# Graph-layer stack on one core: how far ahead the blocks of the adjacency matrix are transposed

## The chip, the cores and the metric

The kernel runs on one core of one Trainium2 chip. The metric is the device time of one execution in microseconds (us), lower is better. The adjacency matrix is 105 MB, far more than the core's on-chip memory (SBUF), so it is streamed from HBM, and a transposed copy is written back and streamed again.

## The reference, cut to what matters

`x` is 5120 x 64, `adj` is 5120 x 5120, all in float32. Four layers follow each other, each with a layer norm and a ReLU before it and its result added to `x`. The first needs both `adj.T` and `adj`; the other four products need `adj` alone.

```
e = mix(h)                     # small products with 64x64 weights
h = adj @ (adj.T @ e)          # layer 0, then layer norm
x = x + adj @ h                # layer 1
T1 = adj @ h; T2 = 2 adj @ T1 - h; T3 = 2 adj @ T2 - T1   # layer 2
out = relu(d * ((adj + I) @ h) * d)                       # layer 3, d = degree ** -0.5
```

## The kernel before, in words

TensorE (PE) contracts over the partitions of its operands. `adj` as it lies in HBM serves for `adj.T @ e`; for `adj @ v` its blocks have to be transposed first. The kernel therefore has two stages.

**Stage one (the groups, 61 to 581 us)** goes once over `adj` by groups of columns. There are NG = 7 groups, g = 0 to 6, of 768 columns (CHUNKS = 6 chunks of 128), the last of 512 (4 chunks). A group's columns lie in SBUF as ten row blocks, `raw[m]`, m = 0 to 9, of 512 rows each (1536 KB; 1024 KB in the last group). There is one `raw` for all groups: block m of group g + 1 is loaded over block m of group g.

While group g is worked on, `group(g)` runs over UNITS = 10 units, u = 0 to 9. A unit is half of the chunks of a pair of row blocks. For each u, TensorE does, in this order:

1. `turn_unit`: transposes a unit that comes later (the unit named `following`), 24 transposes from `raw` into the four PSUM banks `turned` (L492). ScalarE (ACT) copies each bank to `staged` (L677), a ring of STAGED = 3 units.
2. `multiply`: this unit's product for `adj @ t`, from `staged` (L466), which needs the unit to be copied already.
3. `products_for_t(g + 1, u - 1)`: row block u - 1 of the next group, for `adj.T @ e` (L477). It waits until `raw[u - 1]` of group g + 1 has landed.

At u = 0 the list is another: first `products_for_t(g, 9)`, the last block of the group's own `adj.T @ e`; then the transposes, in two parts with the turning of its result around them (L531); then the multiply, and no step 3. In this document the ten rounds of `group(g)` are called rounds 0 to 9. VectorE (DVE) sums the rows of each block (L810) and adds up `h` (L851). In the last group VectorE, ScalarE and GpSimd (POOL) also do the end of layer 0, five row pairs one after another.

The ring `staged` has three units and units 0, 1 and 2 of group 0 are transposed early, ahead of round 0 (TURN_EARLY).

SyncE (SP) issues all large DMAs on one queue, in an order written out by hand. `store(g, u)` writes a copied unit to `adj_t` in HBM (L413), `load_next(g, m)` fetches block m of the next group (L420). A pair of blocks is free for loading only when both of its units have been transposed:

```
def load_next(g, m):
    sp.wait_ge(chunk_turned, chunk_no(g, m // 2 * 2 + 1, chunks(g)))
    sp.wait_ge(deg_summed, SUM_NO[g, m])
...
for u in range(UNITS):
    if u % 2 == 0:
        store(g, u)
    else:
        load_next(g, u - 1)
        store(g, u)
        load_next(g, u)
```

So for each odd unit u the queue gets three transfers in a row: load of block u - 1, store of unit u, load of block u. In the last group the place of the loads is taken by the first tiles for stage two (L425).

**Stage two (the passes, 581 us to the end)** reads the transposed copy in 100 tiles of 1024 KB a pass for five passes, with some tiles serving two passes (304 loads in all), into a ring of 15 slots (`over_wide`, `over_last`, and `staged`, L425), and multiplies each (L466). A slot is loaded again when its tile has been used.

Of the kernel before, what the change touches and what calls it, by code (L numbers as in the profile page):

```python
# [160 lines left out]
def gnn_stack(nc, x_d, adj_d, wu_d, du_d, pu_d, wi_d, di_d, pi_d, gam_d, bet_d, w2_d, b2_d, w3_d, b3_d, out_d):  # L161
    plan = Plan()
    ctx = ExitStack()
    with ctx:
# [124 lines left out]
        FEATURES = [R, E, C2, C1, R]  # L289

        UNITS = 2 * ROWS
        AHEAD = 2
        END_V = 2 * ROWS + 6
        LN_START = [("start", m) for m in range(NB)]
        LN_H = []
# [31 lines left out]
        def chunks(g):  # L327

            return CHUNKS_LAST if g == NG - 1 else CHUNKS

        def chunk_no(g, u, i):

            return g * (UNITS * CHUNKS) + u * chunks(g) + i
# [9 lines left out]
        def staged_of(g, u):  # L343

            i = unit_no(g, u) % STAGED
            return staged[:, i * UNIT_WORDS:i * UNIT_WORDS + chunks(g) * B]
# [114 lines left out]
        def _(pe):  # L461
            def multiply(v, t, tile, count, bank, start, stop):

                for c in range(count):
                    for h in range(2):
                        last = nc.tensor.matmul(bank[h * D:(h + 1) * D, :], v[:, t + c, :],  # L466
                                                tile[:, (2 * c + h) * B:(2 * c + h + 1) * B],
                                                start=start and c == 0, stop=stop and c == count - 1)
                return last

            def products_for_t(g, m):

                pe.wait_ge(raw_in[m], g * 16 + 16)
                columns = chunks(g) * P // 2
                for a in range(SUB):
                    for h in range(2):
                        last = nc.tensor.matmul(t_acc[h * D:(h + 1) * D, 0:columns], E[:, m * SUB + a, :],  # L477
                                                raw_of(g, m)[:, a, h * columns:(h + 1) * columns],
                                                start=(m == 0 and a == 0), stop=(m == NB - 1 and a == SUB - 1))
                if m == NB - 1:  # L480
                    last.then_inc(t_done, 1)

            def turn_unit(g, u, some):

                for i in some:
                    q = chunk_no(g, u, i)
                    if q >= TURN_BANKS:
                        pe.wait_ge(chunk_copied, q - (TURN_BANKS - 1))
                    c, h = u % 2 * (chunks(g) // 2) + i // 2, i % 2
                    for a in range(SUB):  # L490
                        b, sub = divmod(2 * a + h, SUB)
                        last = nc.tensor.transpose(turned[q % TURN_BANKS][:, a * P:(a + 1) * P],  # L492
                                                   raw_of(g, u // 2 * 2 + b)[:, sub, c * P:(c + 1) * P], ident[:, :])
                    last.then_inc(chunk_turned, 1)
# [32 lines left out]
            def turn_t(g):  # L527

                pe.wait_ge(t_copied, g + 1)
                for b in range(chunks(g) // 2):  # L530
                    last = nc.tensor.transpose(t_rows[:, b * P:(b + 1) * P], t_t[:, b * P:(b + 1) * P], ident[:, :])  # L531
                last.then_inc(t_turned, 1)

            def end_of_layer(v):

                m = (v - 2) // 2
                if v % 2 == 0 and 0 <= m < ROWS:
                    pe.wait_ge(h_added, (NG - 1) * ROWS + m + 1)
                    if m >= 2:
                        pe.wait_ge(squared, LN_NO["h", m - 2] + 1)  # L540
                    for a in range(SUB):
                        last = nc.tensor.matmul(aux[m % 2][:, a * P:(a + 1) * P], h_acc[:, m, a * P:(a + 1) * P],  # L542
                                                centring[:, :], start=True, stop=True)
                    last.then_inc(h_rows, 1)
                if v == 2 * ROWS + 2:
                    pe.wait_ge(squared, LN_NO["h", ROWS - 1] + 1)

            def group(g):
                for u in range(UNITS):
                    following = (g, u + AHEAD) if u + AHEAD < UNITS else (g + 1, u + AHEAD - UNITS)  # L550
                    turns = following[0] < NG and following not in [(0, early) for early in TURN_EARLY.values()]
                    if u == 0 and g > 0:
                        products_for_t(g, NB - 1)
                    if turns:
                        turn_unit(*following, range(TURN_BANKS))
                    if u == 0:
                        turn_t(g)
                    if turns:
                        turn_unit(*following, range(TURN_BANKS, chunks(following[0])))
                    if u == 0:  # L560
                        pe.wait_ge(t_ready, g + 1)
                    pe.wait_ge(chunk_copied, chunk_no(g, u, chunks(g)))
                    pair = g * ROWS + u // 2
                    if u % 2 == 0 and pair >= 2:
                        pe.wait_ge(h_added, pair - 1)
                    multiply(t_cur, u % 2 * (chunks(g) // 2), staged_of(g, u), chunks(g) // 2, acc[pair % 2],
                             u % 2 == 0, u % 2 == 1).then_inc(used, 1)
                    if g + 1 < NG and u >= 1:
                        products_for_t(g + 1, u - 1)
                    if g + 1 == NG:  # L570
                        end_of_layer(u)

            pe.wait_ge(e_ready, NB)
            for g in range(NG):
                group(g)

            def open_wait(group):

                before = plan.bank_before[group]
                if before and before[0] == "own":  # L580
                    pe.wait_ge(y_saved, plan.row_no[before[1:]] + 1)
                elif before:
                    pe.wait_ge(part_saved, plan.part_no[before[1:]] + 1)
# [70 lines left out]
        def _(act):  # L654
# [14 lines left out]
            def copy_unit(g, u, some):  # L669
                for i in some:  # L670
                    q = chunk_no(g, u, i)
                    act.wait_ge(chunk_turned, q + 1)
                    if i == 0 and unit_no(g, u) >= STAGED:
                        sem_before, count = stored_by(g, u)
                        act.wait_ge(sem_before, count - 16)
                        act.wait_ge(used, unit_no(g, u) - STAGED + 1)
                    nc.scalar.activation(staged_of(g, u)[:, i * B:(i + 1) * B], turned[q % TURN_BANKS][:, :], ACT.Copy) \  # L677
                        .then_inc(chunk_copied, 1)
# [23 lines left out]
            def copy_t(g):  # L702
                act.wait_ge(t_done, g + 1)
                if g > 0:
                    act.wait_ge(t_turned, g)
                columns = chunks(g) * P // 2
                nc.scalar.activation(t_t[:, 0:columns], t_acc[:, 0:columns], ACT.Copy).then_inc(t_copied, 1)

            def take_t(g):
                act.wait_ge(t_turned, g + 1)  # L710
                if g > 0:
                    act.wait_ge(used, g * UNITS)
                half = chunks(g) // 2
                nc.scalar.activation(t_cur[:, 0:2 * half, :].rearrange("p (h b) d -> p b h d", h=2),  # L714
                                     t_rows[:, 0:half * P].rearrange("p (b h d) -> p b h d", b=half, h=2), ACT.Copy) \
                    .then_inc(t_ready, 1)
# [15 lines left out]

            def group(g):
                for u in range(UNITS):
                    following = (g, u + AHEAD) if u + AHEAD < UNITS else (g + 1, u + AHEAD - UNITS)
                    turns = following[0] < NG and following not in [(0, early) for early in TURN_EARLY.values()]
                    if u == 0:
                        copy_t(g)
                    if turns:
                        copy_unit(*following, range(TURN_BANKS))  # L740
                    if u == 0:
                        take_t(g)
                    if turns:
                        copy_unit(*following, range(TURN_BANKS, chunks(following[0])))
                    if g + 1 == NG:
                        end_of_layer(u)

            for g in range(NG):
                group(g)
# [283 lines left out]
```

## Time and profile before

| | |
|---|---|
| median of 3 runs | 1506.08 us (1505.76 to 1507.82) |
| profiled execution, its own time | 1505.76 us |
| its span, first to last instruction | 1503.9 us |
| TensorE busy | 1468.5 us, 98% of the span |
| DMA read and written | 425 MB and 106 MB, 353 GB/s over the span |
| granted TensorE clock, mean | 0.997 of 2.4 GHz |

The span begins with the first instruction and ends with the last; the time of an execution is some 1.9 us more. All stretches below are given in microseconds from the span's start. A DMA's "landing" is the time from its issue on the queue to the end of its last part.

### The profile page before, as it was taken

How to read it: one execution, taken by the hardware profiler on the slowest of the kernel's cores; microseconds unless marked ns; L12 is line 12 of the kernel's file. 1: busy time of each engine (PE TensorE's matmuls, PEld its weight loads, DVE VectorE, ACT ScalarE, POOL GpSimd, SP SyncE). 2: the span in 40 equal slices, each digit the busy share in tenths (PEclk: the TensorE clock that was granted, in tenths of full speed). 3: DMA queues.
4: the chain of work that ended last, by engine and by line, in shares of the span. 5: the costliest groups of instructions: out<-in, count | busy, mean ns of one | idle time of the engine just before them, and what ended most of it. 6: DMA issues, size and time to landing. Idle time of an engine off the chain costs nothing.

```text
span 1503.9 us, 17963 instructions
## 1 busy us (share of the span) xinstructions
PE 1468.5 (98%) x7901; PEld 628.6 (42%) x7901; DVE 377.2 (25%) x383; ACT 256.9 (17%) x510; POOL 84.4 (6%) x67
## 2 busy tenths in 40 slices
PE   6999999999999998999999999999999999999996
PEld 4555555555555653333333333333333333333331
DVE  5683543443443424110110200000000011110210
ACT  3334334344344352000000000000000000000000
POOL 2300000000000017200000000000000000000000
PEclk9999999999999999999999999999999999999999
DMA  9899999999999999999998777979797845598997
GB/s 325 337 415 414 400 392 389 387 386 399 377 396 361 358 396 423 420 421 421 420 420 316 297 280 294 411 292 356 291 319 269 305 172 226 233 398 336 394 420 303
DMA packets 103217, 532.66 MB, mean 354 GB/s; under 512 B 19388, under 2 KB 19428, under 8 KB 55268
## 3 DMA queue, kind: packets, MB, share of 16 engines
q1 hardware_dynamic: 96052, 529.84, 89.8%
q10 hardware_dynamic: 7088, 1.67, 0.5%
q8 instruction: 63, 1.03, 0.3%
q14 instruction: 14, 0.11, 0.0%
HBM read 425.32 MB, written 106.17 MB: 353 GB/s over the span
## 4 chain that ended last, share of the span: by engine, by line
PE 92%; DMA 6%; DVE 1%; POOL 1%; ACT 0%; issue 0%; ACTq 0%; POOLq 0%; DVEq 0%
PE acc L466 34%; PE turned L466 31%; PE turned L492 12%; PE t_acc L477 12%; DMA over_last<-adj_t 6%; PE t_acc L607 1%; DMA w_in<-in_L_gnn_W_i_dram 0%; PE turned L633 0%; PE turned L639 0%; PE acc L518 0%; PE t_rows L617 0%; PE t_acc L542 0%; POOL rstd L982 0%; PE t_rows L531 0%; ACT staged L677 0%
## 5 line engine op out<-in xcount | busy, mean ns | idle before, releaser
L677 ACT ACTIVATE staged<-turned 128x512 f32<-128x512 f32 x400 | 204.2, 615 | 268.5 <-PE turned L492 268.0
L810 DVE TENSOR_REDUCE deg_part<-raw 128x4 f32<-128x3072 f32 (+1 forms) x70 | 220.1, 3192 | 0.0
L492 PE MATMUL turned<-ident,raw 128*128 128x128 f32 x1600 | 190.7, 275 | 0.0
L492 PEld LDWEIGHTS turned<-ident,raw 128*128 128x128 f32 x1600 | 173.8, 140 | 40.3 <-issue 38.7
L466 PE MATMUL acc<-staged,t_cur 128*64 128x512 f32 x800 | 186.9, 601 | 1.6 <-ACT t_cur L714 1.5
L477 PE MATMUL t_acc<-raw,E 128*64 128x384 f32 (+1 forms) x1120 | 184.2, 473 | 0.0
L466 PE MATMUL turned<-over_last,C 128*64 128x512 f32 x680 | 153.5, 593 | 0.0
L466 PE MATMUL turned<-over_last,R 128*64 128x512 f32 x568 | 130.8, 595 | 4.8 <-DMA over_last<-adj_t 4.8
L477 PEld LDWEIGHTS t_acc<-raw,E 128*64 128x64 f32 x1120 | 79.7, 138 | 103.9 <-issue 97.9
L982 POOL TENSOR_TENSOR rstd<-rstd,minus_half 128x8 f32<-128x8 f32 (+1 forms) x30 | 43.8, 1461 | 1300.6 <-DVE rstd L801 1300.6
L466 PE MATMUL acc<-over_last,R 128*64 128x512 f32 x504 | 114.5, 596 | 0.4 <-DMA over_last<-adj_t 0.4
L466 PEld LDWEIGHTS acc<-staged,t_cur 128*64 128x64 f32 x800 | 51.2, 136 | 88.5 <-issue 75.0
L466 PEld LDWEIGHTS turned<-over_last,C 128*64 128x64 f32 x680 | 48.1, 137 | 93.8 <-issue 93.7
L851 DVE TENSOR_TENSOR h_acc<-acc,h_acc 128x512 f32<-128x512 f32 x30 | 20.7, 691 | 253.2 <-PE acc L466 253.2
L466 PE MATMUL acc<-over_last,C 128*64 128x512 f32 x360 | 81.5, 593 | 0.0
L466 PE MATMUL turned<-over_last,E 128*64 128x512 f32 x336 | 77.8, 594 | 0.0
L466 PEld LDWEIGHTS turned<-over_last,R 128*64 128x64 f32 x568 | 39.2, 137 | 85.4 <-issue 71.6
L956 DVE TENSOR_TENSOR staged<-turned,part 128x512 f32<-128x512 f32 x11 | 7.6, 691 | 251.9 <-PE turned L466 213.5
L466 PEld LDWEIGHTS acc<-over_last,R 128*64 128x64 f32 x504 | 35.2, 138 | 70.0 <-issue 68.0
L757 ACT ACTIVATE part<-turned 128x512 f32<-128x512 f32 x12 | 7.2, 597 | 326.9 <-PE turned L466 326.9
L466 PE MATMUL turned<-staged,R 128*64 128x512 f32 x240 | 55.0, 596 | 2.6 <-DMA staged<-adj_t 2.6
L466 PE MATMUL turned<-staged,C 128*64 128x512 f32 x248 | 57.4, 593 | 0.0
(125 smaller groups left out, 760.7 us busy)
## 6 DMA issues: line engine op xcount, KB each, us to landing
over_last<-adj_t SPq DMA_DIRECT2D x203, 1024.0 KB, 12.1
raw<-in_adj_dram SPq DMA_DIRECT2D x60, 1536.0 KB, 16.1
adj_t<-staged SPq DMA_DIRECT2D x60, 1536.0 KB, 13.3
staged<-adj_t SPq DMA_DIRECT2D x80, 1024.0 KB, 11.0
over_wide<-adj_t SPq DMA_DIRECT2D x21, 1024.0 KB, 10.8
raw<-in_adj_dram SPq DMA_DIRECT2D x10, 1024.0 KB, 11.3
adj_t<-staged SPq DMA_DIRECT2D x10, 1024.0 KB, 9.8
out_dram<-sq ACTq DMA_DIRECT2D x5, 256.0 KB, 30.2
```

Source lines behind the costliest of these rows:

```text
L466: last = nc.tensor.matmul(bank[h * D:(h + 1) * D, :], v[:, t + c, :], tile[:, (2 * c + h) * B:(2 * c + h + 1) * B], start=start and c == 0 ...
L477: last = nc.tensor.matmul(t_acc[h * D:(h + 1) * D, 0:columns], E[:, m * SUB + a, :], raw_of(g, m)[:, a, h * columns:(h + 1) * columns], st ...
L492: last = nc.tensor.transpose(turned[q % TURN_BANKS][:, a * P:(a + 1) * P], raw_of(g, u // 2 * 2 + b)[:, sub, c * P:(c + 1) * P], ident[:, :])
L607: last = nc.tensor.transpose(y_rows_bank[:, a * P:(a + 1) * P], y_sb[r % 2][:, a * P:(a + 1) * P], ident[:, :])
L677: nc.scalar.activation(staged_of(g, u)[:, i * B:(i + 1) * B], turned[q % TURN_BANKS][:, :], ACT.Copy) \
L757: nc.scalar.activation(part[:, m, :], open_bank[plan.bank["dual", p, m]], ACT.Copy).then_inc(part_saved, 1)
L810: nc.vector.tensor_reduce(deg_part[:, of(m), g], raw_of(g, m), AX.X, ALU.add).then_inc(deg_summed, 1)
L851: ins = nc.vector.tensor_tensor(h_acc[:, m, :], acc[pair % 2][:, :], h_acc[:, m, :], ALU.add)
L956: ins = nc.vector.tensor_tensor(y_sb[r % 2], bank, part[:, m, :], ALU.add)
L982: op.tensor_tensor(v, v, minus_half[:, t(0)], ALU.pow).then_inc(pow_ready, 1)
```

## The change

`following`, the unit that is transposed in a round, is the next unit (u + 1) and no longer the one after the next (u + 2). The constant AHEAD = 2 goes. Both the TensorE and the ScalarE stream have the line. Nothing else is edited: the ring `staged` keeps its three units, SyncE's order of issues stays, and so do the units that are transposed early.

```
-        AHEAD = 2
...
 # TensorE, group(g)
-                    following = (g, u + AHEAD) if u + AHEAD < UNITS else (g + 1, u + AHEAD - UNITS)
+                    following = (g, u + 1) if u + 1 < UNITS else (g + 1, 0)
...
 # ScalarE, group(g)
-                    following = (g, u + AHEAD) if u + AHEAD < UNITS else (g + 1, u + AHEAD - UNITS)
+                    following = (g, u + 1) if u + 1 < UNITS else (g + 1, 0)
```

## Rows read from the trace of the kernel before

**Rows 1.** The page: busy time by engine, and DMA share in 40 slices.

```profile
PE 1468.5 (98%) x7901; PEld 628.6 (42%) x7901; DVE 377.2 (25%) x383; ACT 256.9 (17%) x510; POOL 84.4 (6%) x67
...
DMA  9899999999999999999998777979797845598997
```

**Rows 2.** The page: chain of work that ended last, by engine.

```profile
PE 92%; DMA 6%; DVE 1%; POOL 1%; ACT 0%; issue 0%; ACTq 0%; POOLq 0%; DVEq 0%
```

**Rows 3.** Waits of PE, 60 to 515 us (total us, times, longest).

```profile
PE t_rows L531 <- ACT t_t L707: 0.7, 1, 0.7
```

**Rows 4.** Timeline of PE over a group's end: start us, duration us, instructions.

```profile
204.62 2.80 PE L466 MATMUL acc<-staged,t_cur 128*64 128x512 f32 x12
...
215.32 5.33 PE L477 MATMUL t_acc<-raw,E 128*64 128x384 f32 x32
...
223.78 2.80 PE L466 MATMUL acc<-staged,t_cur 128*64 128x512 f32 x12
...
229.28 2.80 PE L466 MATMUL acc<-staged,t_cur 128*64 128x512 f32 x12
231.91 2.75 PE L477 MATMUL t_acc<-raw,E 128*64 128x384 f32 x16
...
239.98 0.49 PE L477 MATMUL t_acc<-raw,E 128*64 128x384 f32 x2
```

**Rows 5.** Loads of an odd unit's round, 229 to 231 us: issue and landing.

```profile
L420 SPq DMA_DIRECT2D raw<-in_adj_dram x2: 368/430/491, 229.4 to 230.7; - x2
...
DMA to landing us min/median/max: 10.6/13.7/16.8
```

**Rows 6.** Landings of all twelve loads of 200 to 300 us.

```profile
DMA to landing us min/median/max: 10.5/14.1/17.8
```

**Rows 7.** Issue and landing of the first two loads after the start, 58 to 61.5 us.

```profile
L420 SPq DMA_DIRECT2D raw<-in_adj_dram x2: 367/368/368, 58.1 to 61.4; - x2
...
DMA to landing us min/median/max: 8.2/10.6/13.0
```

**Rows 8.** The same for the last two, of 1024 KB, 516 to 518 us.

```profile
L420 SPq DMA_DIRECT2D raw<-in_adj_dram x2: 367/694/1021, 516.3 to 517.6; - x2
...
DMA to landing us min/median/max: 8.6/11.0/13.5
```

**Rows 9.** Timeline of PE, last groups and start of stage two.

```profile
516.16 2.80 PE L466 MATMUL acc<-staged,t_cur 128*64 128x512 f32 x12
...
526.96 1.97 PE L492 MATMUL turned<-ident,raw 128*128 128x128 f32 x16
...
531.49 3.62 PE L477 MATMUL t_acc<-raw,E 128*64 128x256 f32 x32
...
579.43 2.07 PE L542 MATMUL t_acc<-centring,h_acc 128*128 128x128 f32 x8 [5.54 <-DVE h_acc L851]
```

**Rows 10.** Timeline of PE, round 0 of group 0.

```profile
61.33 2.80 PE L466 MATMUL acc<-staged,t_cur 128*64 128x512 f32 x12 [0.58 <-ACT t_cur L714]
```

**Rows 11.** Stretches: us, then each engine's busy us, PEclk, DMA share, GB/s.

```profile
578.00:580.00 2.00, 0.57 (x2) 0.57 (x3) 1.89 (x3) 0.00 (x0) 0.05 (x1) 0.70 1.03 434
580.00:582.00 2.00, 2.00 (x10) 1.51 (x10) 1.93 (x5) 0.46 (x1) 1.67 (x2) 0.50 0.99 418
...
584.00:586.00 2.00, 2.00 (x8) 0.62 (x6) 0.00 (x0) 0.00 (x0) 1.92 (x3) 0.59 0.98 410
```

**Rows 12.** The last tile load ahead of stage two: issue and landing.

```profile
L425 SPq DMA_DIRECT2D over_last<-adj_t x1: 382/382/382, 570.7 to 570.7; - x1
...
DMA to landing us min/median/max: 13.9/13.9/13.9
```

**Rows 13.** A stretch of stage two, columns as in rows 11.

```profile
620.00:700.00 80.00, 77.75 (x372) 26.36 (x372) 12.66 (x31) 6.12 (x13) 3.28 (x2) 1.00 1.01 420
```

**Rows 14.** SyncE's timeline, store of unit 2 of the last group.

```profile
537.82 0.32 SPq L413 DMA_DIRECT2D adj_t<-staged  x1
```

**Rows 15.** Landing of the store of 1024 KB issued at 542.8 us.

```profile
DMA to landing us min/median/max: 5.7/5.7/5.7
```

## The prediction

> **What bounds the kernel now.** I read the page first for the busy shares and then for the chain. TensorE is busy for 98% of the span, and DMA stands at nine tenths or more for the first 22 of 40 slices [rows 1]; the chain that ended last is 92% TensorE and 6% DMA [rows 2]. Two resources are close to full in stage one, so the second question is the margin between them. The waits of TensorE from 60 to 515 us [rows 3] say that it never stood for a load there: the row is the largest, 0.7 us, and a second of 0.6 us is for ScalarE as well. Third, the timeline around one group's end [rows 4] gives TensorE's clockwork. From 231.91 to 239.98 is one ordinary round of 8.07 us: products for t, transposes, multiply. Fourth, the landings of the loads [rows 5 to 8] say how long one must be issued ahead. Each pair of rounds moves four transfers of 1536 KB (two loads, two stores), 6.29 MB in 16.1 us, 390 GB/s. The queue is therefore loaded nearly all the time, and a block lands 10.5 to 17.8 us after its issue [rows 6].
>
> **What the change removes and adds.** No instruction goes and none is added; ScalarE's copies and TensorE's 1468.5 us of work stay. What moves is each `turn_unit`, one round later against the multiplies and the products for t, and with it all that hangs on `chunk_turned` and `chunk_copied`: each store and each load of stage one. Their order on SyncE's queue is the same, so the queue's own rhythm is too, 8 us later against the products that need the blocks. Each margin of a load shrinks by one round. The ring `staged` has the same distance as before (a unit is transposed three rounds after the one whose place it takes), so stores gate nothing new, and a unit is still copied a whole round before its multiply. The loads are what counts, and there are four kinds of them.
>
> *Block 9, at a group's end.* After the change its pair is free when unit 9 has been transposed, in round 8. From then to its products TensorE has: multiply, products 7, transposes, multiply, products 8. In the rows that sequence begins at 204.62 and ends half way through the double piece at 215.32, which is 217.99: 13.4 us. The load of block 9 is the third transfer of its round. Transposes end at 229.28 [rows 4], the first load is issued at 229.4, the second at 230.7, and it lands 16.8 us later [rows 5]: 18.2 us after the transposes, and some 0.1 us more for the first weights. TensorE stands for 18.3 - 13.4 = 4.9, say 5.0 us. Before, a round more covered it. From both sides: out of an empty queue the third transfer landed 61.4 + 13.0 - 58.1 = 16.3 us after the first's issue [rows 7], here 230.7 + 16.8 - 229.4 = 18.1, so the wait could be 3.1 us; with the 17.8 of [rows 6] it is 6.0. I take 5.0, from the row of the same place in a running queue. It happens at five group ends (g = 0 to 4): 25 us.
>
> *The sixth end* has loads of 1024 KB. The same sequence runs from 516.16 to 526.96, 10.8 us [rows 9], and the load is issued 1.4 us after the transposes and lands 13.5 later [rows 8]: 15.0 - 10.8 gives 4.2, with the weights 4.3 us (bounds 3.3 and 5).
>
> *Block 0 of the group after next.* There is no step 3 in round 0, so this margin is the shortest of all: unit 1 is now transposed in round 0 and frees the first pair at 223.78 in the rows' place, and products 0 begin at 231.91, 8.1 us later. A load out of an empty queue landed after 8.2 us [rows 7], one with a transfer still under way after 10.6 [rows 5]. The stand of 5 us just before will have emptied the queue, so I take the first: 8.2 + 0.1 + 0.1 - 8.1 = 0.3, rounded up to 0.5 us; the other bound is 2.7. Four times, 2 us. In group 0 the load goes out at 58.1 for units turned early and lands at 66.3; round 0 begins at 61.33 [rows 10], and two multiplies of 2.7 us later, at 66.8, its products are due: nothing. Block 1 lands at 74.4 (61.4 + 13.0) and is due one round later, at 74.9.
>
> *Blocks 2, 4 and 6.* Transposes end at 229.28, the products come at 239.98, 10.7 us later; the load needs 0.1 + 10.6 + 0.1 = 10.8. With 10.5 it is nothing, with the 11.6 of the slowest such load in the stretch it is 1.1, but this one had a backlog ahead of it that a standing TensorE lets drain. I take 0.2 us for each of 15, 3 us (bounds 0 and 12). Blocks 3, 5, 7 land 18.3 us after the transposes and are needed after 18.8: nothing. In the last group's loads 8.6 against 10.0: nothing.
>
> So TensorE reaches the last products of stage one 25 + 4.3 + 2 + 3 = 34.3 us later. DVE's row sums and ScalarE wait with it, and nothing but these products is behind them.
>
> **The clock.** The trace has one stand of this length: 5.54 us ahead of 579.43 [rows 9]. In it the granted clock fell from 2.4 to 1.2 GHz, and it came back at 585.6: 0.70, 0.50, (0.50 once more) and 0.59 in four stretches of 2 us [rows 11]. Half of the time at 1.2 GHz with work is lost: 0.3 + 1.0 + 1.0 + 0.8 = 3.1 us. The six new stands are 4.3 to 5.0 us, a little shorter, and the clock fell late in the one that I have. It may fall at all six (19 us) or at none. I take three: 9.3 us.
>
> **Stage two's start.** From block 9's landing on, the DMA queue has 21 transfers of 1024 KB to do before the tiles that TensorE meets first have all landed (ten stores, eleven tiles). Before, it did them from 533.3 (the second half of the piece at 531.49) to 584.6 (570.7 + 13.9) [rows 9, 12] nearly without a break, 51.3 us. From there it runs at 420 GB/s, 2.5 us a tile, and TensorE catches up with it: 2.25 us idle in 620 to 700 [rows 13]. A delay of the queue is thus a delay of the end. After the change, store and tile 0 come at once (5.0 us), but unit 1 is copied only about 4.6 us after products 9 begin (the place of 537.82 now [rows 14]) and its store takes at least 5.7 [rows 15]: 10.3 instead of 7.5. Eighteen more at 2.5 give 55.3 against 51.3: 4.0 us (bounds 2 and 5). The stand of 5.54 us gets shorter by one unit's transposes, 1.9 us, as the last transposes move between the end-of-layer steps; stage two's queue takes that gain back, so it is in the sum as nothing.
>
> **Sum.** 34.3 + 9.3 + 4.0 = 47.6 us. The profiled execution took 1505.8 us, so 1553.4; the median of the runs is 0.3 above it: 1554 us.
>
> **A rule that speaks against this.** The Trainium skill, DMA: Bandwidth & Descriptors, section "Anatomy of one DMA", gives a transfer 2.0 us and its bytes at 436 GB/s (fitted for GpSimd's path; these go by SyncE). By this, an estimate from that page, the three transfers of a round land after 2.0 + 3 x 3.6 = 12.8 us, within the 13.4, the first alone after 5.6, and the sum would be close to zero. The trace disagrees: out of the empty queue the first took 8.2 us and the third ended 16.3 us after the first's issue [rows 7].
>
> **The rivals.**
> *Waits without the clock.* The same waits, but 4 to 5 us of standing never lower the clock. For it: the one fall seen came about 5 us into the stand. 1506 + 34.3 + 4.0 = 1544 us. Chance 0.22.
> *Waits with more.* The clock falls at every end, and block 0 takes its 10.6: 1544 + 19 + 9 = 1572. For it: a transfer's 10.6 was seen even where a gap in issues preceded it. Chance 0.15.
> *Hidden.* With TensorE now and then late, the queue is emptier and its three transfers come within 13.4 us: overhead and data at 420 GB/s, 11.2 + 2.2. Then blocks 0 to 8 are in time too and only what is left at the start of stage two shows, if that: 1506 to 1509. Against it: rows 7, and an idle 1024 KB store with 3.2 us over its data time. Chance 0.06.
> *Faster.* If no load is late, the last group's stand of 5.54 us becomes 3.7 us, the clock may stay up there (3.1 us), and the queue, with issues more evenly spread, might lose the small breaks that it has: at most -5 us, 1501. It decides from a third-transfer landing below 12 us, which no row has. Chance 0.03.
> The forecast has 0.54.
>
> **How the numbers follow.** The time is that of the forecast. Low end of the sum: 5 x 3.1 + 3.3 + 0 + 2 = 21, no clock, 1527, raised a little to 1530 since it too needs all bounds at once. High end: 5 x 6.0 + 5 + 10 + 12 + 19 + 5 = 81, 1587, of which I cut the top, since it needs all bounds at once: 1577. This holds the forecast, the first rival and most of the second; outside lie about 0.15. About 0.2% (3 us) is what a measurement of this kernel can tell from no change. Slower by more: 0.91; within: 0.06; faster: 0.03.
>
> **What the profile after would show.** TensorE idle ahead of L477, released by the DMA of `raw`, once for each group at the double piece x32 (which splits), 4 to 6 us each, six times; smaller ones at the first L477 of a group. Waits of SyncE and landings as before, or shorter. Granted clock 0.5 behind some of the stands. TensorE's busy time greater by the slow stretches alone. The span from block 9 of the last group to the first caught-up tile longer by 4 us; then the same length to the end. I am wrong if L477 stands at each pair of rounds (the queue is then the bound, and slower than thought), if landings shrink to 13 us, or if a wait of `multiply` on ScalarE's copies shows up.

## The result and the profile after

The changed kernel is slower: 1550.74 us (median of 4 runs, 1549.36 to 1553.0) against 1506.4 us, ratio 1.030, 95% interval 1.0285 to 1.0316, or 44.3 us. Its profiled execution took 1554.13 us (span 1552.3 us), 3.4 us over the median, so the profile shows a little more loss than the runs.

The page after, busy time and the chain by engine, where rows 1 and 2 stand before. All line numbers are one less than before.

```profile
PE 1485.6 (96%) x7901; PEld 632.2 (41%) x7901; DVE 379.7 (24%) x383; ACT 256.7 (17%) x510; POOL 84.4 (5%) x67
...
PE 81%; DMA 14%; ACT 1%; POOL 1%; DVE 1%; issue 0%; SPq 0%; ACTq 0%; POOLq 0%; DVEq 0%
```

Two things are to be seen. The chain has 14% DMA instead of 6%. And TensorE is busy 17.1 us longer with the same 7901 instructions: 1.3 us of that lie ahead of round 0 of group 0, where the granted clock stayed at 2.4 GHz in both kernels, and 15.8 us behind it, where the clock fell. The waits of TensorE from 0 to 640 us (total us, times, longest) name the first; in that stretch no such line existed before:

```profile
PE t_acc L476 <- DMA raw<-in_adj_dram: 27.9, 10, 4.7
```

The timeline around one group's end, to be held against [rows 4]:

```profile
219.34 2.79 PE L465 MATMUL acc<-staged,t_cur 128*64 128x512 f32 x12
221.97 2.75 PE L476 MATMUL t_acc<-raw,E 128*64 128x384 f32 x16
229.06 5.39 PE L476 MATMUL t_acc<-raw,E 128*64 128x384 f32 x16 [4.34 <-DMA raw<-in_adj_dram]
234.38 1.97 PE L491 MATMUL turned<-ident,raw 128*128 128x128 f32 x16
...
237.57 2.80 PE L465 MATMUL acc<-staged,t_cur 128*64 128x512 f32 x12
240.30 2.84 PE L491 MATMUL turned<-ident,raw 128*128 128x128 f32 x24
```

TensorE stands 4.34 us for block 9, and then the products of that block take 5.39 us where products of the same form take 2.75 in the row above. The piece x32 of before has split in two at the wait. This comes six times: 4.64, 4.34, 4.71, 4.21, 4.35 and 4.36 us, 26.6 us together. Five small stands of 0.1 to 0.4 us are left, 1.4 us; the shortest is not in the line on the waits above, which begins at 0.15 us.

Issue and landing of the loads of blocks 8 and 9 ahead of that stand, and of blocks 0 and 1 of the next group behind it (compare [rows 5, 7]):

```profile
L419 SPq DMA_DIRECT2D raw<-in_adj_dram x2: 368/372/377, 211.4 to 212.7; - x2
...
DMA to landing us min/median/max: 10.1/13.2/16.3
```

```profile
L419 SPq DMA_DIRECT2D raw<-in_adj_dram x2: 367/417/467, 237.6 to 239.0; - x2
...
DMA to landing us min/median/max: 7.4/11.1/14.7
```

Block 9 lands at 212.7 + 16.3 = 229.0. Block 0 comes out of an empty queue in 7.4 us, and TensorE does not wait for it here. In the four groups that have such a load behind a stand it took 7.4 to 8.4 us, and the one wait for it was 0.1 us.

Stretches of 2 us through that stand and through another one (columns as in rows 11: us, five engines' busy us, PEclk, DMA share, GB/s):

```profile
225.00:227.00 2.00, 0.00 (x0) 0.00 (x0) 1.14 (x1) 0.00 (x0) 0.00 (x0) 1.00 1.07 436
227.00:229.00 2.00, 0.00 (x0) 0.00 (x0) 0.00 (x0) 0.00 (x0) 0.00 (x0) 0.63 1.05 445
229.00:231.00 2.00, 1.94 (x6) 0.76 (x8) 1.96 (x1) 0.00 (x0) 0.00 (x0) 0.50 0.36 154
231.00:233.00 2.00, 2.00 (x10) 0.74 (x8) 1.40 (x1) 0.00 (x0) 0.00 (x0) 0.50 0.07 31
233.00:235.00 2.00, 2.00 (x12) 0.81 (x9) 0.00 (x0) 0.49 (x1) 0.00 (x0) 0.66 0.00 0
...
318.00:320.00 2.00, 0.94 (x6) 0.54 (x8) 0.96 (x1) 0.00 (x0) 0.00 (x0) 0.92 0.51 217
320.00:322.00 2.00, 2.00 (x10) 0.79 (x8) 2.00 (x1) 0.00 (x0) 0.00 (x0) 0.50 0.15 61
322.00:324.00 2.00, 2.00 (x11) 0.76 (x8) 0.40 (x1) 0.40 (x1) 0.00 (x0) 0.72 0.00 0
```

Read the last three columns. The granted clock falls from 2.4 to 1.2 GHz while TensorE stands and is back only some 5 us after the work has resumed. It fell at every one of the six stands. In the second one shown, where work resumes at 319.06, it falls only just behind the stand and is back after 4 us; over the six it was back 3 to 5.5 us after the work had resumed. And the DMA share drops from full to 0.36, 0.07 and 0.00: for some 5 us the queue has next to nothing to do, because the next loads wait for unit 1, which is transposed only in round 0. The queue is the last to be late and then the first to be idle.

**Where the time went.** Measured from the start of round 0 of group 0 to the end (63.71 to 1552.3, before 61.33 to 1503.9), since the preamble of this execution happened to be 2.4 us longer; the row that begins it:

```profile
63.71 3.65 PE L465 MATMUL acc<-staged,t_cur 128*64 128x512 f32 x16 [0.58 <-ACT t_cur L713]
```

| part | us |
|---|---|
| stands for `raw`, to products 9 of the last group | +28.0 |
| slow clock behind the first five of them | +14.1 |
| one unit's transposes less before that point | -1.85 |
| from there to the end (976.3 against 970.6 us), with that unit's transposes and the sixth slow clock | +5.7 |
| sum | +46.0 |

The second row is what remains of the 40.3 us by which products 9 of the last group come later in the stage (575.96 - 63.71 against 533.3 - 61.33).

### The profile page after: what moved, and what is told of

Its sections match the earlier page's. It is cut to its first block, busy times and chain, and to the rows that moved or that the text cites. A ratio compares the mean times of both kernels' runs of the same rounds, so it can differ in the third digit from the quotient of the medians.

```text
span 1552.3 us, 17963 instructions
## 1 busy us (share of the span) xinstructions
PE 1485.6 (96%) x7901; PEld 632.2 (41%) x7901; DVE 379.7 (24%) x383; ACT 256.7 (17%) x510; POOL 84.4 (5%) x67
## 4 chain that ended last, share of the span: by engine, by line
PE 81%; DMA 14%; ACT 1%; POOL 1%; DVE 1%; issue 0%; SPq 0%; ACTq 0%; POOLq 0%; DVEq 0%
PE turned L465 30%; PE acc L465 29%; PE t_acc L476 10%; PE turned L491 9%; DMA raw<-in_adj_dram 9%; DMA over_last<-adj_t 5%; ACT staged L676 1%; PE t_acc L606 1%; POOL rstd L981 1%; DMA w_in<-in_L_gnn_W_i_dram 0%; PE turned L632 0%; PE turned L638 0%; PE t_rows L616 0%; PE acc L517 0%; POOL E L998 0%
## 5 line engine op out<-in xcount | busy, mean ns | idle before, releaser
L476 PE MATMUL t_acc<-raw,E 128*64 128x384 f32 (+1 forms) x1120 | 200.3, 504 | 28.1 <-DMA raw<-in_adj_dram 27.9
L850 DVE TENSOR_TENSOR h_acc<-acc,h_acc 128x512 f32<-128x512 f32 x30 | 20.7, 691 | 216.0 <-PE acc L465 216.0
## 6 DMA issues: line engine op xcount, KB each, us to landing
adj_t<-staged SPq DMA_DIRECT2D x60, 1536.0 KB, 12.7
```

The source lines that it names most:

```text
L850: ins = nc.vector.tensor_tensor(h_acc[:, m, :], acc[pair % 2][:, :], h_acc[:, m, :], ALU.add)
```

## The experiments

In all of them `turned_in(g, u)` gives the units that are transposed in a round, with a distance `ahead` for each unit. The kernel before ran beside each batch, at medians of 1507.4, 1507.4 and 1507.3 us; ratios are against it. Beside the changed kernel it stood at 1506.4 us, so what an experiment wins over the changed kernel is about 1 us more when it is counted by way of the kernel before.

| kernel | us | ratio, 95% interval | stands at products 9, us (sum of six) |
|---|---|---|---|
| changed kernel | 1550.7 | 1.0285 to 1.0316 | 4.2 to 4.7 (26.6) |
| unit 9 early | 1540.3 | 1.021 to 1.0244 | 3.2 to 3.9 (20.9) |
| units 0, 1 early | 1532.5 | 1.0151 to 1.0179 | 1.1 to 2.7 (13.1) |
| units 0, 1 and 9 early | 1521.5 | 1.0075 to 1.0109 | 1.0 to 1.6 (7.5) |
| only units 0, 1 late | 1524.6 | 1.0105 to 1.0138 | 2.0 to 3.3, none at the sixth (12.7) |
| unit 9 early, half loads | 1507.4 | 0.9992 to 1.0011 | none |
| last group alone | 1509.4 | 1.0003 to 1.0021 | one of 1.0 |
| all but the last group | 1546.0 | 1.0239 to 1.0271 | 3.3 to 4.5 (25.2) |
| stands filled | 1538.3 | 1.0192 to 1.0219 | 0.4 to 1.1 left |
| before, its last stand filled | 1507.0 | 0.999 to 1.0008 | none |

**Unit 9 early.** Blocks 8 and 9 are loaded one round sooner than in the changed kernel, as before.

```
+def ahead(g, u):
+    return 2 if u == UNITS - 1 else 1
```

> The changed kernel, but unit 9 of each group is transposed together with unit 8 in round 7, so block 9 is freed in the round in which it was before; all other units one round ahead. Theory (the stands at block 9 and the clock that they lower are nearly all of the loss): no stand of over 1 us at the last products of a group, clock at 2.4 GHz through stage one, what stays is 1.4 us of small stands and some 5 us at stage two's start: 1512 us (1509 to 1516). Rival (the queue as a whole is too slow once it is a round later): the stands move to other blocks of the group, 1530 or more.

Measured: 1540.3 us, a clear miss for the theory of the prediction. The issues and landings of blocks 8 and 9 at the first group's end, and TensorE's stand:

```profile
L428 SPq DMA_DIRECT2D raw<-in_adj_dram x2: 367/390/413, 117.1 to 118.8; - x2
...
DMA to landing us min/median/max: 14.8/17.8/20.7
```

```profile
139.59 4.11 PE L485 MATMUL t_acc<-raw,E 128*64 128x384 f32 x12 [3.94 <-DMA raw<-in_adj_dram]
```

Block 9 was issued at 118.8 and landed at 139.5, 20.7 us later; in the changed kernel it was issued at 124.3 and landed at 140.9, 16.6 us later. Counted from the start of round 0 (62.9 here, 63.7 there) the issue came 4.7 us sooner and the landing 0.6 us. The landings up to there follow each other at 3.8 us without a gap (120.6, 124.4, 128.1, 132.0, 135.7, 139.5). The queue was at full pace already, so the time from issue to landing was a backlog and not a property of the load.

**Unit 9 early with half of each load.** The kernel of the first experiment; it leaves out half of the rows of each later block, so the products see old rows there.

```
-src = adj_v[:, m, :, (g + 1) * GW: ...]
+src = adj_v[:, m, 0:SUB // 2, (g + 1) * GW: ...]   # and raw_of(...)[:, 0:SUB // 2, :]
```

> The kernel of the first experiment (unit 9 together with unit 8) with each block's load for groups 1 to 6 cut to two of its four row tiles, 768 KB for 1536; TensorE and VectorE work on what lies there, so adj.T and the copy hold old rows. Order and number of transfers stay. Theory (there the transfers landed back to back, so the queue's pace made the stands): with some 19 us less for the queue to move in a group, no stand at block 9, clock at 2.4 GHz, 1508 us (1505 to 1510). Rival (a fixed time from issue to landing, or TensorE's own order, makes the stands): stands of 2 us and more stay, 1525 or more.

Measured: 1507.4 us, as expected, and no stand. All waits of TensorE from 60 to 530 us:

```profile
PE t_rows L539 <- ACT t_t L714: 0.7, 1, 0.7
PE acc L474 <- ACT t_cur L721: 0.6, 1, 0.6
```

With the same order, the same number of transfers and the same transposes, less data takes the loss away whole. Halving the load also shortens a single one, to 5.0 us out of an empty queue, so this run by itself does not tell the queue's pace from the time of one load. The first experiment does: there 4.7 us of earlier issue brought a landing only 0.6 us earlier. Together they show the queue's pace as a cause.

**Only units 0 and 1 late.** The issue of block 9 is where it was before; only the break at a group's start is left.

```
+    return 1 if u < 2 else 2
```

> The changed kernel with units 2 to 9 of each group two rounds ahead again and only units 0 and 1 one round ahead, so that round 0 transposes units 1 and 2. Theory (block 9's landing is set by the queue's pace from the group's first load on, not by its own issue): the first load of a group still goes out a round late, behind a break in the queue; 7.4 us for it and 18 more transfers at 3.76 us end 75.1 us later, and products 9 come 75.5 us later: stands of 0 to 2 us at block 9, the clock may stay up, 1508 to 1518 us. Rival (the issue of block 9 alone decides, and the first experiment failed for another reason): no stand at all and 1508. Rival 2 (any loss at the group's start is carried to block 9 in full): stands of 3 us and more, 1535.

Measured: 1524.6 us, between the theory and the second rival. In the second group block 0 and block 9 were issued and landed so:

```profile
L428 SPq DMA_DIRECT2D raw<-in_adj_dram x1: 367/367/367, 147.9 to 147.9; - x1
...
DMA to landing us min/median/max: 7.5/7.5/7.5
```

```profile
L428 SPq DMA_DIRECT2D raw<-in_adj_dram x1: 434/434/434, 205.8 to 205.8; - x1
...
DMA to landing us min/median/max: 19.5/19.5/19.5
```

From 155.4 to 225.3 the queue moved 18 transfers, 3.88 us each and not the 3.76 that I had put into the expectation. That is 77.4 us from the issue to the end instead of 75.1. The expectation had products 9 due after 75.5 us; without the stand they would have begun at 223.0, after 75.1 us, and the difference of 2.3 us is this stand (2.37). At 3.88 us a group's 20 transfers fill 77.6 us of its 81.2; the spare is 3.6 us. The break at the group's start (12.6 us between two landings, 142.8 and 155.4, where 3.9 is the pace) is 8.7 us, more than that. With it the group's transfers fill 86.3 us, and from this group's stand back to the one before it are 86.2.

**Units 0 and 1 early.** The other half: no break at a group's start, but block 9 issued late.

```
+    return 2 if u < 2 else 1
```

> The other half: units 0 and 1 of each group two rounds ahead, units 2 to 9 one round. The queue has no break at a group's start, but block 9 is again issued in round 8, one transposed unit (2.8 us) more ahead of its need than in the changed kernel, as round 8 now transposes two units. Theory (a block lands at the later of two times: the queue's pace, or 16.4 us after its round's issue): stands at block 9 of 4.4 - 2.8 = 1.6 us, clock up, 1515 to 1522 us. Rival (only the queue's pace counts, so that its lead at the start is enough): no stand, 1510.

Measured: 1532.5 us, slower than expected. The stand in the second group, and a cost that I had overlooked:

```profile
227.47 2.80 PE L485 MATMUL t_acc<-raw,E 128*64 128x384 f32 x16 [2.25 <-DMA raw<-in_adj_dram]
230.87 0.55 PE L539 MATMUL t_rows<-ident,t_t 128*128 128x128 f32 x3 [0.59 <-ACT t_t L714]
231.99 2.79 PE L474 MATMUL acc<-staged,t_cur 128*64 128x512 f32 x12 [0.58 <-ACT t_cur L721]
```

The stands are 2.2 us in the mean for 1.6 expected. Blocks 8 and 9, issued at 209.3 and 210.6, landed after 10.6 and 16.8 us, the figures of [rows 5] again. So the issue of block 9 is a cause too. The two waits on ScalarE come from round 0 having nothing to transpose while the group's result is turned: 1.2 us a group, 7 us in all, which no other kernel of the series but the next has. The clock fell twice in stage one.

**Units 0, 1 and 9 early.** Both halves together.

```
+    return 2 if u < 2 or u == UNITS - 1 else 1
```

> Both halves: units 0, 1 and 9 of each group two rounds ahead, units 2 to 8 one round. Theory (a block lands at the later of the queue's pace and some 16.4 us after its round's first issue, and here both are eased): block 7 lands 16.4 us after unit 7's transposes, four more transfers at 3.8 to 3.9 us end 31.8 us after them, and products 9 come 32.2 us after: stands of 0 to 0.5 us at block 9 and no fall of the clock at a group's end. What stays is the 1.2 us a group, 7 us in all, in which TensorE waits for its turned result with nothing to transpose in round 0, and 2 to 4 us at stage two's start: 1517 us (1514 to 1521). Rival (the two do not add, a third cause holds block 9): stands of 1.5 us or more as in either half, 1525 to 1530.

Measured: 1521.5 us, just above the range given. The clock did not fall in stage one and the 7 us are there. The two remedies add, but stands of 1.0 to 1.6 us stay, where 0 to 0.5 was expected; the one in the second group:

```profile
224.54 1.83 PE L485 MATMUL t_acc<-raw,E 128*64 128x384 f32 x10 [1.60 <-DMA raw<-in_adj_dram]
```

Most of that stand can be followed. The expectation counted 16.4 us from unit 7's transposes to the landing of block 7. But the load of block 7 is the third transfer of its round, issued 1.3 us after the first, and the 16.4 us run from its own issue:

```profile
L428 SPq DMA_DIRECT2D raw<-in_adj_dram x2: 368/373/378, 190.8 to 192.2; - x2
...
DMA to landing us min/median/max: 10.2/13.3/16.4
```

It landed at 208.6, and the four transfers behind it took 15.9 us for 15.4. Against the spare of 0.4 us expected, this makes a stand of 1.3 + 0.5 - 0.4 = 1.4 us, of the 1.6 measured. This is worked out from one group; no run tried it by itself.

**The stands filled.** The changed kernel, with work for TensorE ahead of products 9.

```
+def fill(count):
+    for i in range(count):
+        nc.tensor.transpose(t_rows[:, (i % 4) * P:(i % 4 + 1) * P], ident[:, :], ident[:, :])
 ...
+    fill(32)
     products_for_t(g, NB - 1)
```

> The changed kernel with 32 more transposes of the identity into an idle PSUM bank ahead of each products 9, about 3.7 us of work that TensorE does while it would stand for block 9. No load comes earlier. Theory (17 us of the loss are TensorE's work at 1.2 GHz behind the stands): the clock stays at 2.4 GHz, the stand with its filling is as long as before, 1534 us (1531 to 1538). Rival (the slow stretches are covered by the next wait for a load, so the clock costs nothing of its own): 1551, or more by what the filling does not hide.

Measured: 1538.3 us, 12.4 less than the changed kernel, with 192 instructions more. The waits for `raw` that are left, all groups:

```profile
PE t_acc L476 <- DMA raw<-in_adj_dram: 4.7, 8, 1.1
```

The mean clock went from 0.987 to 0.999; it fell only in the last 4 us of the span, where TensorE has no work, as in the kernel before. The slow clock is a cost of its own, 12 us here. Profile against profile, from round 0 of group 0 to the end, the filled kernel takes 1474.3 us for 1488.6. That is 14.3 us less, close to the 15.8 us of added busy time of that stretch. Of the rest, some 1.2 us went to waits of TensorE for VectorE's features `R` (2.5 us for 1.2).

**The last group alone, and all but the last.**

```
+    return 1 if g == NG - 1 else 2     # first
+    return 2 if g == NG - 1 else 1     # second
```

> One round ahead for the units of the last group alone, two rounds for groups 0 to 5. Theory (the later stores of the last group delay the tiles that stage two begins with): no load of a block is late, the stand ahead of the last end-of-layer step is 2 to 4 us instead of 5.5, and yet the end is 4 to 6 us later: 1510 to 1512 us. Rival 1 (the ring of tiles hides it): 1506. Rival 2 (the shorter stand, and the clock kept up by it, count): 1501 to 1503.

> The other half: one round ahead in groups 0 to 5, two rounds for the units of the last group. Theory: all six stands at block 9 stay, since these come from unit 9 of groups 0 to 5, and the 4 to 6 us of stage two's start are gone: 1545 to 1547 us. Rival (the last group's distance costs nothing): the same as the changed kernel, 1551.

Measured: 1509.4 us, 1.9 more than before (interval 0.5 to 3.2), and 1546.0 us, 4.7 less than the changed kernel. The change costs little in the last group by itself, below the 4 to 6 us expected. In the second kernel the sixth stand is 3.3 us for 4.4, which is part of its 4.7. The last end-of-layer step in the first:

```profile
580.02 1.55 PE L550 MATMUL t_acc<-centring,h_acc 128*128 128x128 f32 x8 [2.64 <-DVE h_acc L857]
...
597.77 2.79 PE L474 MATMUL acc<-over_last,R 128*64 128x512 f32 x12 [1.07 <-DVE R L811]
```

The stand of 5.54 us [rows 9] is 2.64, and yet the end is not earlier. The queue is later, as the prediction had it. The last tile load ahead of stage two [rows 12] was issued and landed here:

```profile
L433 SPq DMA_DIRECT2D over_last<-adj_t x2: 368/375/382, 575.9 to 576.4; - x2
...
DMA to landing us min/median/max: 12.2/13.2/14.2
```

This is the 21st transfer behind block 9, and it landed at 590.6, 56.9 us after that block; in the changed kernel it was 58.6 us, in the kernel before 53.5 us (51.3 from products 9, as the prediction counts).

**The last stand filled, in the kernel before.**

```
+if v == 2 * ROWS:
+    for i in range(40):
+        nc.tensor.transpose(turned[TURN_BANKS - 1][:, (i % 4) * P:(i % 4 + 1) * P], ident[:, :], ident[:, :])
```

> The kernel before with 40 transposes of the identity (4.6 us) put into the stand of 5.5 us ahead of the last end-of-layer step, so that the clock does not fall there. Theory (stage two waits for its tiles soon after, and takes back whatever is won ahead of it): the clock stays at 2.4 GHz, TensorE reaches stage two's first tiles 3 us earlier and waits some 3 us more for tiles from 640 us on, no change in the end: 1507 (1506 to 1508). Rival (time won there is kept): 1504.

Measured: 1507.0 us against 1507.4, no change. But the time went elsewhere than expected. Stage two's start in this kernel:

```profile
575.50 4.59 PE L538 MATMUL turned<-ident 128*128 128x128 f32 x40
581.14 1.16 PE L545 MATMUL t_acc<-centring,h_acc 128*128 128x128 f32 x8 [1.05 <-DVE h_acc L854]
...
590.06 7.09 PE L466 MATMUL acc<-over_last,R 128*64 128x512 f32 x32 [0.75 <-DVE R L808]
598.88 3.65 PE L466 MATMUL acc<-over_last,R 128*64 128x512 f32 x16 [1.73 <-DVE R L808]
```

The step takes 1.16 us at full clock instead of 2.07. Of the 3.1 us won, 2.5 are lost at two new waits for the features `R` of VectorE, behind the end of the layer, before any tile is late. Waits for tiles from 640 to 800 us grew only from 2.3 to 2.8 us.

## Why the prediction came out as it did, point by point

The forecast was 1554 us (1530 to 1577), measured 1550.7; 47.6 us of loss against 44.3. The places were the ones named, but some terms were off, and the account of what makes a block late was half of the truth. That the total came within 3.3 us is in part luck, as errors of both signs are in it.

- *Block 9, 25 + 4.3 us:* measured 26.6. At the first three ends the load landed 16.3 to 17.0 us after its issue for the 16.8 taken from [rows 5], so the size was nearly right. The reasoning behind it failed in part. I read those 16.8 us as the load's lead time; the unit 9 experiment shows that more lead only lengthens them. A block of an odd unit lands at the later of two times: some 16.4 us after its own issue, which comes 1.3 us after the round's first, and the queue's pace of 3.8 to 3.9 us a transfer since its last break. In the changed kernel the two lie about 1 us apart (stands of 26.6 us in all, against 20.9 with block 9 issued sooner). The row of before showed both at once and could not tell them apart; that the queue has little to spare could have been seen in the text's own 390 GB/s needed and 420 GB/s reached.
- *Block 0, 2 us:* measured 0.1, in one of four groups; out of the empty queue it landed after 7.4 to 8.4 us for 8.2. That the stand would empty the queue was right.
- *Blocks 2, 4 and 6, 3 us:* measured 0.6, at blocks 2 and 6 of one group. Of the other small stands, 0.3 us fell on a block 1 and 0.4 us on block 8 of the last group's loads, both put at nothing.
- *The clock, 9.3 us:* the term that was mis-sized most. It fell at six of six stands and not at three. TensorE's busy time from round 0 on grew by 15.8 us, and with the stands filled 12.4 us came back. The single row of before [rows 11] gave 3.1 us a fall; 14.1 us over five is 2.8. I had argued that a stand somewhat shorter than the one seen might not lower the clock; stands of 3.2 us did so too, in the unit 9 experiment.
- *Stage two's start, 4.0 us:* measured 1.9 in the last group alone. Here a term was missing. The sum ran from products 9 of the last group, and by then one unit's transposes fewer are done, so that point itself comes 1.85 us sooner. 4.0 - 1.85 = 2.1 is what the experiment shows. The queue's 21 transfers, put at 55.3 us, took 56.9 in that kernel. From products 9 to the end its profiled execution, 1.4 us over its median, is 4.7 us longer than that of before. In the changed kernel that stretch is 5.7 us longer, the sixth slow clock included.
- *That gains ahead of stage two are taken back:* the result holds, the place was wrong. I named the tile queue; VectorE's features took 2.5 of the 3.1 us first.
- *A wait of `multiply` on ScalarE's copies,* named as a sign of being wrong, did show, once and in the last round of stage one. The prediction had a unit copied a whole round before its multiply; in that round no transposes stand between the two.

```profile
619.46 1.94 PE L465 MATMUL acc<-staged,t_cur 128*64 128x512 f32 x8 [1.04 <-ACT staged L676]
```

- *The rivals.* "Hidden" did not come: it needed the three transfers of a round within 13.4 us, and in the rows after they took 17.6 (211.4 to 229.0). The Trainium skill, DMA: Bandwidth & Descriptors, section "Anatomy of one DMA", gives its fit per DMA and for GpSimd's path. The trace disagrees already for a single load out of the empty queue, which took 7.4 us here; 5.6 us is the estimate from that page. "Waits without the clock" would have been 1544 and fell with the first row on the clock; of "waits with more" the clock's part came and block 0's did not. The errors of the sum partly cancel: the clock's was too small by 3 to 7 us, the stands' and stage two's too large by 6 and 2.

Left open: why stands of nearly the same length, 2.0 to 2.7 us, lowered the clock in five cases and not in the other four, and what makes up the last stands with both halves early in the groups that were not followed.

## What to carry to other kernels

A distance between producer and consumer is worth what it gives the resource with the least spare time, and here that is the transfer queue, not TensorE: work out a period's transfers at the full pace, set them against the period, and compare the spare with the longest stretch in which the queue can be left without an issue. A landing time read in a loaded trace is a backlog as much as a latency, so issuing one load earlier need not land it earlier. And a stand of TensorE of 3 to 5 us cost some one and a half times its length here (4.4 and 2.8 us), for the work behind it ran at half clock; where it could not be avoided, filling it with idle transposes paid.

## What the runs showed of the hardware that was not expected

- The granted clock fell to 1.2 GHz at all 19 stands of 3.2 to 4.7 us at products 9 (three kernels with six each, one with one), at five of nine stands of 2.0 to 2.7 us, and at none of 1.6 us or less.
- A load of 1536 KB landed 7.2 to 8.4 us after its issue out of an empty queue, 9.5 to 11.0 us as the first of its round in the changed kernel with a store still under way, and a full queue moved one in 3.8 to 3.9 us. Halving the loads brought the single one to 5.0 us.
